# Two heads side by side on TensorE's rows, all batches' stacks resident, and the row maximum split into bf16 parts before its transpose

**Profile.** The page is one execution under the profiler, slowest core; times in us unless marked ns, Lnnn a source line. Parts: engine busy times, 40 slices in busy tenths (PEclk is TensorE's granted clock), DMA queues, the critical chain, the costliest instruction groups (busy, mean ns, idle before and its releaser), DMA issues.

```text
span 1023.7 us, 10437 instructions
## 1 busy us (share of the span) xinstructions
PE 633.1 (62%) x3583; PEld 329.2 (32%) x3604; DVE 620.5 (61%) x1267; ACT 449.2 (44%) x810; POOL 190.6 (19%) x255
## 2 busy tenths in 40 slices
PE   2488886858875668786552332331565585439993
PEld 1012222212221256553441221220333342337652
DVE  4387774766750477622877889877544343973543
ACT  2016564646664546554231644552243353024553
POOL 3000000000000244403432324312100001450121
PEclk8559997989997769887775555555677798668997
DMA  8500041050023220000000300020211200000000
GB/s 294 92 15 1 2 51 13 2 63 0 2 36 46 31 31 1 2 1 1 0 1 8 11 0 0 1 31 1 32 18 20 32 3 0 1 1 1 1 21 21
DMA packets 24900, 22.73 MB, mean 22 GB/s; under 512 B 8704, under 2 KB 24072, under 8 KB 24592
## 3 DMA queue, kind: packets, MB, share of 16 engines
q1 hardware_dynamic: 24848, 22.06, 13.2%
HBM read 7.08 MB, written 1.05 MB: 8 GB/s over the span
## 4 chain that ended last, share of the span: by engine, by line
PE 37%; DVE 28%; ACT 11%; issue 8%; DMA 7%; SPq 5%; POOL 3%; ACTq 0%; DVEq 0%; POOLq 0%
PE ps L517 29%; DMA arena<-parts 5%; PE ps L524 5%; DVE max_t L1156 3%; SPq L427 3%; ACT x_t L852 3%; PE ps L637 2%; SPq L434 2%; DVE ln_st L1113 1%; DVE arena L1425 1%; DVE arena L1211 1%; DMA q_st<-max_p 1%; DVE arena L1271 1%; DVE arena L1442 1%; DVE arena L1204 1%
## 5 line engine op out<-in xcount | busy, mean ns | idle before, releaser
L1156 DVE TENSOR_REDUCE max_t<-ps 128x1 f32<-128x512 f32 x256 | 159.1, 681 | 66.4 <-PE ps L517 66.3
L517 PE MATMUL ps<-arena,q_st 125*128 125x512 bf16 (+2 forms) x768 | 143.1, 297 | 85.0 <-DMA arena<-parts 42.6
L909 ACT ACTIVATE arena<-ps 128x1024 f32<-128x1024 f32 x128 | 128.8, 1024 | 95.8 <-PE ps L517 92.8
L1537 POOL TENSOR_TENSOR ln_rs<-ln_mv,consts 128x4 f32<-128x4 f32 x32 | 7.6, 239 | 628.6 <-DVE ln_mv L1116 628.5
L517 PE MATMUL ps<-arena,v_aug 128*32 128x512 f32 (+1 forms) x768 | 107.7, 634 | 26.7 <-ACT o_f L915 16.5
L517 PE MATMUL ps<-q_st,arena 128*128 128x512 bf16 (+1 forms) x299 | 109.6, 404 | 8.1 <-DMA q_st<-max_p 6.0
L517 PEld LDWEIGHTS ps<-arena,q_st 125*128 125x128 bf16 (+1 forms) x768 | 53.0, 110 | 188.7 <-DVE max_t L1156 72.5
L517 PE MATMUL ps<-mats,arena 128*128 128x128 f32 x544 | 77.3, 296 | 14.2 <-POOL arena L1605 12.5
L517 PEld LDWEIGHTS ps<-mats,arena 128*128 128x128 f32 x544 | 69.9, 205 | 24.6 <-DVE arena L1230 12.6
L524 PE MATMUL ps<-mats,x_t 128*128 128x128 f32 x80 | 20.0, 397 | 82.3 <-ACT x_t L852 82.3
L852 ACT ACTIVATE x_t<-ln_in,ln_rs 128x128 f32<-128x128 f32 x96 | 39.5, 485 | 35.9 <-POOL ln_rs L1540 35.9
(11 more groups left out here) (210 smaller groups left out, 1141.3 us busy)
## 6 DMA issues: line engine op xcount, KB each, us to landing
q_st<-parts SPq DMA_DIRECT2D x72, 128.0 KB
arena<-parts SPq DMA_DIRECT2D x24, 128.0 KB
mats<-in_mats SPq DMA_DIRECT2D x1, 2688.0 KB, 14.4
x_t<-in_x_t SPq DMA_DIRECT2D x1, 1024.0 KB
out_x<-x_t SPq DMA_DIRECT2D x16, 64.0 KB, 1.6
rows<-in_rows SPq DMA_DIRECT2D x1, 960.0 KB
arena<-parts SPq DMA_DIRECT2D x48, 19.2 KB
x_f<-in_x_f SPq DMA_DIRECT2D x1, 768.0 KB, 5.3
```

The source lines that it names most:

```text
L517: return nc.tensor.matmul(out, lhs, rhs, start=start, stop=stop, **k)
L909: nc.scalar.activation(e_buf[:, g % 2, hh, :, :], ps[:, 2 * (i % 2):2 * (i % 2) + 2, :], ACT.Exp, scale=SCALE).then_inc(S["exp"], 1)
L1156: nc.vector.tensor_reduce(max_t[:, u % 2, r % TB, r // TB:r // TB + 1], ps[:, banks[0], :], AX_X, ALU.max, negate=True).then_inc(S["a_max" ...
```

**Starting point.**

| | before |
|---|---|
| median of 3 runs | 1023.76 us (1022.25 to 1027.68) |
| span of the profiled execution | 1023.7 us |
| TensorE busy | 633.1 us (62%) |
| VectorE busy | 620.5 us (61%) |
| ScalarE busy | 449.2 us (44%) |
| GpSimd busy | 190.6 us (19%) |
| chain of waits, by engine | PE 37%, DVE 28%, ACT 11%, issue 8%, DMA 7% |

**Task.**

```python
q = (x @ w_Q).reshape(Bs, Ts, H, HD).transpose(0, 2, 1, 3)
k = (x @ w_K).reshape(Bs, Ts, H, HD).transpose(0, 2, 1, 3)
v = (x @ w_V).reshape(Bs, Ts, H, HD).transpose(0, 2, 1, 3)
scores = jnp.einsum('bhtd,bhsd->bhts', q, k) / jnp.sqrt(jnp.asarray(HD, x.dtype))
probs = jax.nn.softmax(scores, axis=-1)
attn = jnp.einsum('bhts,bhsd->bhtd', probs, v)
...
x = _layernorm(x + _L0_attn_ref(x, L0_attn_w_Q, L0_attn_w_K, L0_attn_w_V), axis=-1)
```

**Patch.**

- A stack of 48 rows, and the three rows of the maximum with it (51), now sits on partitions 0 to 63 for an even head and 64 to 127 for an odd one. Products read 48 or 51 rows of one half instead of 125 or 128 rows, and consecutive products alternate between the halves.
- With two heads in one column of memory, the stacks of all four batches fit, and no stack waits for "b" of an earlier batch. A stack is written by 24 DMAs of half the size instead of 12. The key stack of batch 0 is issued from ScalarE's queue, the query stack from SyncE's, ahead of most loads of constants.
- GpSimd splits the maxima in three bf16 parts before the transpose, which is then of bf16; one ScalarE copy and two DMAs follow, where two ScalarE casts, two VectorE subtractions and three DMAs were. GpSimd also splits q and k of batches 1 to 3, sets the ones, and does the residual sum before the layer norm.
- "b" goes through two heads at a time, in four ring buffers of exponentials instead of two, and the product with v follows every second step. "a" runs 44 tiles ahead instead of 48, and the maximum's transpose comes two steps after its last tile.

```diff
 
 
 MAX_ROW = P - 3
+HP = NH // 2
+PAIR = STACK + 3
+UNIT = HP // 2
+AHEAD = 44
 
...
-        max_r = sb("max_r", [HALF, SEQ])
+        max_r = sb("max_r", [P, TB, HALF])
+        max_b = sb("max_b", [P, 2, TB, 3 * HALF], BF16)
+        max_p = sb("max_p", [3 * HALF, 2, SEQ], BF16)
...
-        k_st = arena[:, 8192:].bitcast(BF16).rearrange("p (u h q) -> p u h q", u=2, h=NH)
-        e_buf = arena[:, 0:8192].rearrange("p (u h c q) -> p u h c q", u=2, h=4, c=2)
+        q4 = q_st[:, :, :, :].rearrange("p u h q -> p (u h q)").rearrange("p (b h q) -> p b h q", b=NB, h=HP)
+        k4 = arena[:, 8192:].bitcast(BF16).rearrange("p (b h q) -> p b h q", b=NB, h=HP)
+        e_buf = arena[:, 0:8192].rearrange("p (r h q) -> p r h q", r=4, h=4)
+
+        def half(t, e, rows_, b, hp, lo, hi):
+
+            return t[64 * e:64 * e + rows_, b, hp, lo:hi]
         zs = arena[:, 0:2 * TB * NH * CTX].rearrange("p (u t h k) -> p u t h k", u=2, t=TB, h=NH)
...
             yield ("proj", 0)
             yield ("stack", 0)
             yield ("proj", 1)
-            yield ("stack", 1)
-            n_a, late = NB * NH * TB, None
-            for k in range(NB * NH * 2):
+            n_a, n_b = NB * NH * TB, NB * NH * 2
+            for k in range(n_b):
                 if k in (16, 40):
                     yield ("proj", 2 if k == 16 else 3)
-                if k in (32, 64):
-                    yield ("stack", 1 + k // 32)
+                if k in (4, 28, 52):
+                    yield ("stack", 1 + k // 24)
                 if k in EARLY:
                     yield ("cross", EARLY.index(k))
-                ahead = []
-                if late is not None:
-                    ahead.append(("max", late))
-                    late = None
-                while made < min(n_a, 2 * k + 48):
-                    ahead.append(("a", made))
+                if k in late:
+                    yield ("max", late.pop(k))
+                n, first = min(n_a, 2 * k + AHEAD), made
+                while made < n:
+                    if made == first + 1 and k > 0:
+                        yield ("b_first", k)
+                    yield ("a", made)
                     made += 1
                     if made % (HALF * TB) == 0:
-                        late = made // (HALF * TB) - 1
-                        if k == 0:
-                            ahead.append(("max", late))
-                            late = None
-                ahead.insert(1 if k > 0 else len(ahead), ("b_first", k))
-                yield from ahead
-                g, hh = k // 4, k % 4
+                        yield ("split", made // (HALF * TB) - 1)
+                        late[k + 2] = made // (HALF * TB) - 1
+                    if k == 0 and made == HALF * TB + 4:
+                        yield ("max", late.pop(2))
+                if k == 0 or made == first:
+                    yield ("b_first", k)
+                if k % 8 == 2 and k > 8:
+                    yield ("copy", k // 8 - 1)
                 yield ("b", k)
-                if hh == 1 and g > 0:
-                    yield ("pv_first", g - 1)
-                if hh == 3 and g > 0:
-                    yield ("pv", g - 1)
-                if hh == 0 and g > 2 and g % 2 == 1:
-                    yield ("copy", g // 2 - 1)
-                if hh == 2 and g > 2 and g % 2 == 1:
-                    yield ("norm", g // 2 - 1)
-                    if (g // 2) % 4 == 0:
-                        yield ("ln_a", g // 8 - 1)
-                if hh == 3 and g % 8 == 3 and g > 8:
-                    yield ("ln_b", g // 8 - 1)
-            g = NB * NH * 2 // 4
-            yield ("pv_first", g - 1)
-            yield ("pv", g - 1)
-            yield ("copy", g // 2 - 1)
-            yield ("norm", g // 2 - 1)
+                if k % 2 == 1 and k > 1:
+                    yield ("pv", (k - 3) // 2)
+                if k % 8 == 4 and k > 8:
+                    yield ("norm", k // 8 - 1)
+                    if k % 32 == 4:
+                        yield ("ln_p", k // 32 - 1)
+                if k % 32 == 6 and k > 32:
+                    yield ("ln_a", k // 32 - 1)
+                if k % 32 == 10 and k > 32:
+                    yield ("ln_b", k // 32 - 1)
+            yield ("pv", n_b // 2 - 1)
+            yield ("copy", n_b // 8 - 1)
+            yield ("norm", n_b // 8 - 1)
+            yield ("ln_p", NB - 1)
             yield ("ln_a", NB - 1)
...
-            return u // 2, (u % 2) * HALF
+            return u // 2, (u % 2) * UNIT
+
+        def score(i):
+
+            u, r = divmod(i, HALF * TB)
+            return u, unit(u)[0], unit(u)[1] + r // (2 * TB), r // 2 % TB, r % 2
+
+        def weight(k):
+
+            return k // 32, 2 * (k // 8 % 4) + k % 2, k % 8 // 2
...
+            sp.dma_start(mats[:, len(MATS) - 1, :], d["mats"][:, len(MATS) - 1, :]).then_inc(S["load_i"], 16)
+
+            def stacks(t, b, src, part_of):
+
+                for s in range(SLOTS):
+                    for e in range(2):
+                        at = 64 * e + s * HD
+                        sp.dma_start(t[at:at + HD, b, :, :], src[64 * e:64 * e + 64, part_of[s], :])\
+                          .then_inc(S[f"stack_dma{b}"], 16)
+
+            sp.wait_ge(S["q_lo"], 1)
+            stacks(q4, 0, parts[:, 0], Q_PART)
+            sp.dma_start(x_t[:, :, :], d["x_t"]).then_inc(S["load_s"], 16)
             sp.dma_start(cols[:, :], d["cols"]).then_inc(S["load_s"], 16)
-            sp.dma_start(mats[:, len(MATS) - 1, :], d["mats"][:, len(MATS) - 1, :]).then_inc(S["load_s"], 16)
             sp.dma_start(ctx_f[:, :], d["ctx_f"]).then_inc(S["load_s"], 16)
-            sp.dma_start(x_t[:, :, :], d["x_t"]).then_inc(S["load_s"], 16)
             sp.dma_start(mask[:, :, :], d["mask"]).then_inc(S["load_s"], 16)
...
             for kind, i, banks in self_attention():
-                if kind == "stack":
-                    sp.wait_ge(S["q_lo"], i + 1)
-                    sp.wait_ge(S["setup"], 1 + i % 2)
-                    if i >= 2:
-                        sp.wait_ge(S["st"], NH * 2 * (i - 1))
-                    stacks(q_st, i, parts[:, 2 * (i % 2)], Q_PART)
-                    sp.wait_ge(S["k_lo"], i + 1)
-                    sp.wait_ge(S["setup_dve"], 1 + i % 2)
-                    stacks(k_st, i, parts[:, 2 * (i % 2) + 1], K_PART)
+                if kind == "stack" and i > 0:
+                    sp.wait_ge(S["q_low"], i)
+                    stacks(q4, i, parts[:, 2 * (i % 2)], Q_PART)
+                    sp.wait_ge(S["k_low"], i)
+                    sp.wait_ge(S["ones_k"], i + 1)
+                    stacks(k4, i, parts[:, 2 * (i % 2) + 1], K_PART)
...
-                        sp.dma_start(q_st[at:at + 1, b % 2, h0:h0 + HALF, :], max_p[:, i % 2, j, :])\
+                    sp.wait_ge(S["m_cp"], i + 1)
+                    for e in range(2):
+                        at = 64 * e + STACK
+                        sp.dma_start(q4[at:at + 3, b, h0:h0 + UNIT, :], max_p[3 * UNIT * e:3 * UNIT * e + 3 * UNIT, i % 2, :])\
                           .then_inc(S[f"m_dma{i}"], 16)
...
-                        pe.wait_ge(S[f"stack_dma{b}"], 16 * 2 * SLOTS)
+                    u, b, hp, t, e = score(i)
+                    if i % (NH * TB) == 0:
+                        pe.wait_ge(S[f"stack_dma{b}"], 16 * 4 * SLOTS)
                     out = take(banks[0], ("a_max", i + 1))
-                    mm(out, tall(q_st, b, MAX_ROW, h, t * P, t * P + P), tall(k_st, b, MAX_ROW, h, 0, SEQ))\
+                    mm(out, half(q4, e, STACK, b, hp, t * P, t * P + P), half(k4, e, STACK, b, hp, 0, SEQ))\
                         .then_inc(S["a_s"], 1)
...
-                    out = take(banks[0], ("m_res", i + 1))
+                        pe.wait_ge(S["setup"], 2)
+                    pe.wait_ge(S["m_split"], i + 1)
+                    out = take(banks[0], ("m_cp", i + 1)).bitcast(BF16)
                     for t in range(TB):
-                        last = nc.tensor.transpose(out[0:HALF, t * P:(t + 1) * P], max_t[:, i % 2, t, :], ident)
+                        last = nc.tensor.transpose(out[0:3 * HALF, t * P:(t + 1) * P], max_b[:, i % 2, t, :],
+                                                   ident_b[:, :])
                     last.then_inc(S["m_t"], 1)
                 elif kind in ("b_first", "b"):
-                    g, hh = divmod(i, 4)
-                    q, sp_ = divmod(g, 2)
-                    b, h = q // 4, 4 * (q % 4) + hh
+                    b, hp, c = weight(i)
                     if i % 16 == 0 and kind == "b_first":
-                        pe.wait_ge(S[f"m_dma{i // 16}"], 48)
-                    j = kind == "b"
-                    c = 2 * sp_ + j
-                    out = take(2 * (i % 2) + j, ("exp", i + 1))
-                    last = mm(out, tall(k_st, b, P, h, c * P, c * P + P), tall(q_st, b, P, h, 0, SEQ))
+                        pe.wait_ge(S[f"m_dma{i // 16}"], 32)
+                    e = int(kind == "b_first")
```

(162 more changed lines are left out.)

51 lines of the change are left out of this document (15 added, 36 removed).

**Outcome.** The edit saved 4.4% of the run time.

| | before | after |
|---|---|---|
| median, runs beside each other | 1023.85 us | 980.63 us (980.45 to 981.51) |
| ratio | | 0.9555, 95% interval 0.9513 to 0.9597 |
| span of the profiled execution | 1023.7 us | 978.8 us |
| first score tile's maximum starts | 41.5 us | 39.0 us |
| exponentials, first to last start | 73.8 to 340.7 us | 64.9 to 292.5 us |

The change saves 43.2 us (4.2%) by the medians and 44.9 us between the two profiled executions. In those, going by the starts of the exponentials, 8.9 us come before the first of the 128 steps and 39.3 us in the steps; 3.3 us go again behind them.

The account below looks back on a forecast made before the run. TensorE's in-order stream was taken to set the pace before, VectorE after; about 60 us saved in the steps and 8 us at the start sum to 68 us, giving 956 us, range 928 to 986.

Parts of the forecast that it names:

- the 128 steps: First third of the program, score tiles from 40.8 to about 345 us: about 272 us before, saving about 60 us.
- The direction: Whole kernel: faster by over 0.5% at a chance of 0.94, within 0.5% at 0.03, slower at 0.03.
- the limit: In the steps: VectorE has the least work to spare, two reductions a step of 0.62 us each.
- The start: Before the steps: the 14.9 us key stack wait shrinks by about 8 us; the first maximum has a shorter path.
- The pace: Undisturbed steps: TensorE's stream near 1.8 us a step gives way to VectorE at about 1.45 us, 186 us for 128.
- Normalisation, layer norm and losses: VectorE's part of each step beside 1.24 us of reductions: some 0.15 us plus some losses, together about 1.45 us.
- The stacks: In the steps: resident stacks remove the two later stack waits, which stood with 20.2 and 18.5 us.
- The waits of 25 us left for the maxima: In the steps: 25 us left for maxima's DMAs queueing behind stack transfers, at the end behind the cross-attention's.
- the predicted case: DMA queue in the steps: the maxima's DMAs wait behind stack transfers, within the 25 us left for such waits.
- The split of the maximum: At the start: only a shorter path for the first maximum, within the about 8 us; no size of its own.
- The rival: Halves not overlapping, TensorE at lower clock, slow GpSimd splits: steps above 2.1 us, about 1035 us; slower had chance 0.03.

**Why the prediction was right and where it was not.**

The prediction was 956 us with a range of 928 to 986; measured were 980.6 us. The direction and the limit were right, the gain was 43 us instead of 68 us.

**Where the missing time went.** Between the two profiled executions 44.9 us were gained, 23.1 us fewer than 68. The prediction had the 128 steps fall from 272 to 211 us (186 of work and 25 of waits), about 60 us saved; from first to last exponential they fell from 266.9 to 227.6 us, 39.3 us. So 5 us were never there to be saved, 16 us are work in the steps that took longer than forecast, and 0.6 us more went into waits. The start gave 8.9 us for a forecast of 8, and behind the steps 3.3 us were lost, which the prediction did not have; why is not known.

**Main cause of the outcome.** Score products of two heads on separate halves of TensorE's rows start together (0.01 us apart) instead of 0.22 us after one another, so undisturbed steps run at VectorE's pace: four reductions for two steps in 2.48 us. With all products on one half (the odd heads' scores left out, the even heads' made twice), and nothing else changed, the kernel took 1011.2 us in the one execution at a like clock, 30.6 us more, with TensorE busy 39.9 of 40 us. The second cause is the split of the maximum before its transpose: with the old split put back alone the kernel took 1005.6 us, 24.9 us more. These do not add up to the gain: 30.6 and 24.9 us together are more than the 43 us gained. Each was measured with the other in place, and which limit counts depends on the other. The groups of eight steps tell them apart: without a maximum in them they took 12.8 us before, 12.1 us with all products on one half and 10.6 us in the changed kernel and with the old split alike; with a maximum in them 15.5 us before, 12.5 us on one half, 13.3 to 14.6 us with the old split and 11.4 us in the changed kernel.

**The pace.** The prediction said that TensorE's in-order stream at about 1.8 us a step would give way to VectorE at 1.45 us. Right in kind, and 1.3 to 1.42 us in undisturbed stretches. TensorE's own work fell there from 1.47 us a step (busy 11.8 us in the eight steps from 247.7 us before) to 1.18 us (9.4 us in those from 201.7 us after), where the prediction had 1.4 and 1.0 us. But over all 128 steps, with TensorE's waits for DMAs taken out, it is (227.6 - 25.6) / 128 = 1.58 us. Normalisation, layer norm and losses were put at 0.21 us a step; this term was 0.13 us a step too small, 16 us in all, the largest part of the miss. The groups of eight steps from steps 24, 32, 40, 72 and 96 took 13.8 to 16.2 us instead of 10.6 to 11.4. Layer norm, projections or the first work of the cross-attention fall into four of them; TensorE waited 8.2 us in all for the layer norm's results. Its granted clock was lower in some, 0.79 from 181 to 197 us. What each of these cost is not separated.

**The stacks: a step that failed, though no term of the sum.** The prediction said that resident stacks remove two waits of 20.2 and 18.5 us. Those were lengths of DMA pieces in the chain of waits, during which TensorE and VectorE had other work for part of the time. TensorE's idle time for stack DMAs before was 42.6 us, of which 28.2 us was the first one at the start, so 14.4 us for both. Idle time is not the whole price either: after such a wait TensorE's granted clock was lower, 0.60 in the 8 us behind the first of the two and 1.00 in the 22 us after those (window; busy time of PE, PEld, DVE, ACT, POOL; clock, DMA share, GB/s):

```profile
160.00:168.00 8.00, 7.49 (x27) 1.79 (x29) 4.05 (x6) 3.07 (x3) 0.00 (x0) 0.60 0.00 1
168.00:190.00 22.00, 18.50 (x107) 6.39 (x108) 15.82 (x28) 14.95 (x19) 0.00 (x0) 1.00 0.00 1
```

The eight steps at each wait (from step 40 and from step 72) took 26.1 and 27.3 us before and 13.8 and 16.2 us after the change. But putting the waits back in the changed kernel brought the same steps only to 17.9 and 19.3 us, and the whole to 982.1 us, 1.4 us over the changed kernel and within the scatter of its own runs. So most of what those steps gained did not come from residency alone; the stack's shorter transfer (22.6 after 27.5 us), the later need for it and GpSimd's share of the splits remain, and were not tried alone. In part residency may have been eaten up by the queue: with the maxima's DMAs moved to ScalarE's queue, putting the waits back cost 9.3 us (975.7 after 966.4 us).

**The waits of 25 us left for the maxima.** TensorE waited 17.5 us for maxima, 15.7 of it before the last unit, behind 36 stack DMAs of the cross-attention on SyncE's queue, and 8.1 us for the stack of batch 1: 25.6 us together. The larger part came as predicted: with the maxima's DMAs alone moved to ScalarE's queue the longest wait fell from 15.7 to 5.7 us and the kernel took 966.4 us, 14.2 us less. The 8.1 us are the reverse of the predicted case, a stack issued behind the first maximum, and they went with the same move. That the sum meets the 25 us so closely is luck.

**The split of the maximum.** The prediction gave it only a shorter path for the first maximum. The rows to price it stood in the trace of before (work, mean, idle time before it):

```profile
L1167 DVE TENSOR_TENSOR max_p<-max_r,max_p 8x512 bf16<-8x512 f32 x8 | 5.4, 679 | 5.5 <-ACT max_p L903 5.5
L1164 DVE TENSOR_TENSOR max_r<-ps,max_p 8x512 f32<-8x512 f32 x8 | 5.4, 678 | 10.9 <-ACT max_p L901 10.9
```

What it removes is 10.8 us of VectorE's subtractions and 16.1 us in which VectorE stood for ScalarE's casts, with the old split in the changed kernel. It was not counted as a term of its own. The pace of 1.45 us left the subtractions out, so their removal was in the sum without being named.

**The start.** The prediction took 8 us off the wait for the key stack. The first score tile came only 2.5 us earlier (the reduction at 39.0 instead of 41.5 us); the other 6.4 us of the 8.9 us gained up to the first exponential came after it. With the old split alone put back 4.4 us of them were lost (first exponential at 69.3 instead of 64.9 us); four fewer tiles ahead are 2.5 us at 0.62 us each. So the term met its size, but less than a third of it by the step that was named; the agreement is luck.

**The rival** was that the halves do not overlap, that TensorE stays at the lower clock and that GpSimd is slow. The halves overlap, and GpSimd's four operations for a unit take 0.21 to 0.25 us each. The clock came in part: over the 128 steps the mean granted clock was 0.94 before and 0.87 after the change. It is not shown that the smaller number of rows did it: in undisturbed stretches, as from 197 to 230 us, it was 1.00 with the same products.

**Open.** Where no maximum falls in, eight steps without overlap took 12.1 us, against 12.8 us in the kernel before. The order of steps and the four exponential buffers may account for these 0.7 us; they were not tried alone. Nor was the move of the query and key splits from VectorE to GpSimd. A run with one half, the stack waits and the old split together took 1105 to 1124 us and can't tell, as its granted clock was 0.66 to 0.68.

**What to carry to other kernels.**

A DMA piece in the chain of waits is not what its removal gives: read the idle time of the engine that waits for it, stall by stall. When a loop is bound by an in-order engine, count for each operation put on it also the round trip that it stands still for; here that was larger than the work (16.1 against 10.8 us), and both stood in the trace before the change. Sum what falls between the regular steps too: it was the largest miss here. Transfers that were made early so that nobody waits for them can delay a small urgent one issued behind them, so give the small one another queue.

**What was not expected of the hardware.**

With score products that don't overlap, TensorE was busy 39.9 of 40 us at a granted clock of 0.97 in one execution, and in another kernel with the same products 39.5 of 40 us at 0.50. The same program took 1011.2 us in one execution and 1078 to 1091 us in three, with mean granted clocks of 0.741 and 0.68 to 0.69. The kernels whose TensorE had idle time in these steps stayed at 0.735 and above in every execution. So a fully busy TensorE was not sure of the full clock; why it was held at the lower level in some executions these runs don't show. Part of the busy time is an effect of the low clock, as products take longer at it, and the ends of matmuls are modelled. The Trainium skill says in TensorE: Matmul & The Clock Gate, What's actually happening, that the throttled state is the default and activity releases it; the stretch at 0.50 with the engine busy 39.5 of 40 us does not agree.
